# A linear-attention and feed-forward block on one core: the next slot's prelude moved between the states, with buffers of its own

### What is the reference?

```python
def _ssm_forward(hidden_states, z, ...):     # ctx (4, 512, 256) and layernorm(x) (4, 512, 512)
    x = jnp.einsum('ed,bld->bel', in_proj_w, hidden_states)
    ...                                      # causal convolution of 4 taps, per channel
    u = jax.nn.silu(xc + conv_b[None, :, None])
    x_dbl = jnp.einsum('ke,bel->bkl', x_proj_w, u)
    ...                                      # dt_lo, Bm, Cm: 16, 16 and 16 rows
    delta = jax.nn.softplus(jnp.einsum('er,brl->bel', dt_proj_w, dt_lo) + dt_proj_b[None, :, None])
    def step(state, xs):                     # 16 states for each of 512 channels, 512 steps
        d_t, B_t, C_t, u_t = xs
        dA = jnp.exp(d_t[..., None] * A)
        state = state * dA + (d_t * u_t)[..., None] * B_t[:, None, :]
        y_t = jnp.einsum('ben,bn->be', state, C_t)
        return (state, y_t)
    ...
    y = y + D[None, :, None] * u
    y = y * jax.nn.silu(z)
    return jnp.swapaxes(y, 1, 2)

x = x + ssm(ctx, layernorm(x))
x = x + ffn(layernorm(x))     # routed tokens only: rmsnorm, (wv, wo), rmsnorm, silu(gate) * up, down; FF 1408
x = x + xattn(layernorm(x))   # softmax over (ctx Wq)(ctx Wk)^T, applied to the columns of x
x = x + tern(layernorm(x))    # w1, w3, w2 quantised to -1, 0, 1 times a mean; hidden size 1365
```

### What does the change do?

ORDER is written anew for the slots with and without attention, the first, the ternary and the last one; items marked `<` belong to the slot before and `>` to the slot after. The prelude of the next slot now stands between states 8 and 15 and the end of the slot before (nend, head, y, a) between states 0 and 3. `delta`, `tmp1`, `lnw`, `dBu` (three instead of two, which now also takes the place of `hc`) and the stacked B and C rows have buffers of their own for this; `u` lives in `xin`, and the gated output in `a`. The products `attn` and `xattn` become two rounds each of the two misc banks. All slots form one straight program without loop and without barriers between phases. The new ORDER of the slots with attention stands for the others.

```diff
     "attention": """
-        q d0 d1 k ctxload l1g:0 hmid:0 l1:0 hmid:1 l1g:1 bdt l1:1 l1g:2 e0 l1:2 e1 l1d:0 l1g:3 dl0 l1:3 l1d:1
-        l1g:4 t0 l1:4 dl1 sp:0 l1d:2 e2 l1g:5 t1 sp:1 l1:5 l1d:3 e3 l1g:6 l1:6 l1d:4 t2 l1g:7 t3 sp:2 l1:7 acc0
-        hmid:2 l1d:5 l1g:8 nstart bc0 l1:8 zn l1d:6 h0 bc1 n:0 l1g:9 l1:9 h1 l1d:7 l1g:10 bc2 n:1 l1:10 bc3 n:2
-        l1d:8 l1x:10 l1d:9 bc4 n:3 z l1d:10 l1end x1load bc5 n:4 ffg:0 ff:0 ffg:1 ff:1 bc6 n:5 gate zload ffg:2
-        ff:2 ffd:0 bc7 n:6 bc8 n:7 ffg:3 ff:3 bc9 n:8 ffd:1 ffg:4 ff:4 bc10 n:9 ffd:2 ffg:5 bc11 n:10 ff:5 ffd:3
-        bc12 n:11 ffg:6 ff:6 ffd:4 bc13 n:12 ffg:7 ff:7 ffd:5 bc14 n:13 ffg:8 ff:8 ffd:6 bc15 n:14 ffg:9 ff:9
-        n:15 ffd:7 ffg:10 nend head:0 ff:10 ffd:8 ffx:10 y0 y1 head:1 ffd:9 ffd:10 >xp0 >xp1 ffend a0 a1 c0 c1
-        >conv:0 >conv:1 xattn x3 >score >attn >u""",
+        l1g:0 bc1 <nend n:0 l1:0 q l1g:1 <head:0 acc0 k ctxload l1:1 <y0 <y1 e0 l1d:0
+        bc2 n:1 <head:1 l1g:2 l1:2 e1 l1d:1 <a0 <a1 t0 l1g:3 bc3 n:2 l1:3 score at0 at1 hmid:0 e2 l1d:2 hmid:1 t1
+        l1g:4 l1:4 bc4 n:3 e3 hmid:2 t2 l1d:3 l1g:5 h0 h1 l1:5 l1d:4 bc5 n:4 t3 l1g:6 l1:6 l1d:5 l1g:7 l1:7
+        l1d:6 bc6 n:5 l1g:8 l1:8 l1d:7 l1g:9 l1:9 l1d:8 bc7 n:6 l1g:10 l1:10 ffg:0 l1x:10 l1d:9 ff:0 l1d:10 ffg:1
+        l1end x1load bc8 n:7 ff:1 ffg:2 ffd:0 ff:2 z ffg:3 bc9 n:8 ffd:1 ff:3 ffg:4 gate ff:4 ffd:2 >xp0 >xp1
+        bc10 n:9 ffg:5 ffd:3 ff:5 >conv:0 ffg:6 bc11 n:10 >conv:1 ffd:4 ff:6 ffg:7 >u ffd:5 bc12 n:11 >bdt ff:7
+        ffg:8 ffd:6 >dl0 >dl1 bc13 n:12 ff:8 >sp:0 ffg:9 ffd:7 ff:9 ffg:10 bc14 n:13 >sp:1 ff:10 ffd:8 ffx:10
...
 
...
-        xin = sb("xin", [P, KD, TAPS - 1 + T])
-        delta, du = sb("delta", [P, KD, T]), sb("du", [P, KD, T])
-        dBu = [sb(f"dBu{i}", [P, KD, T]) for i in range(2)]
-        hc = [sb(f"hc{i}", [P, KD, T]) for i in range(2)]
+        xin = sb("xin", [P, KD, T + 4])
+        edge = sb("edge", [P, KD, TAPS - 1])
+        delta, du = [sb(f"delta{i}", [P, KD, T]) for i in range(2)], sb("du", [P, KD, T])
+        dBu = [sb(f"dBu{i}", [P, KD, T]) for i in range(3)]
+        tmp1, lnw = sb("tmp1", [P, KD, T]), sb("lnw", [P, KD, T])
+        tmp2 = sb("tmp2", [P, 2, T])
         bcs = [sb(f"bcs{i}", [P, 2, T]) for i in range(3)]
         acc = sb("acc", [P, KD, T])
-        gz = sb("gz", [P, KD, T])
         carry = sb("carry", [P, KD, DS])
         x1 = [sb(f"x1_{i}", [P, NT, DM]) for i in range(2)]
...
-        split_b = [sb("b_hi", [96, T], BF16), sb("b_mid", [96, T], BF16), sb("b_stack", [96, T], BF16)]
...
 
-        cT, u2, qk, xc, tmp1, tmp2 = hc[0], hc[1], hc[0], dBu[0], dBu[1], acc
+        cT, u2, qk = tT, xin[:, :, 0:T], tmp1
         qT = qk[:, 0:2, :].rearrange("p a b -> p (a b)")
         kT = qk[:, 2:4, :].rearrange("p a b -> p (a b)")
-        prob = [gz[:, 2 * i:2 * i + 2, :].rearrange("p a b -> p (a b)") for i in range(2)]
+        gated = a[:, :, :].rearrange("p t n -> p (t n)").rearrange("p (c n) -> p c n", c=KD)
+
+        def prob(s, r):
+            return delta[(s + 1) % 2][:, 2 * (r % 2):2 * (r % 2) + 2, :].rearrange("p a b -> p (a b)")
...
-        def phase(slots, then=None):
+        def program(slots):
             sched = []
-            for slot, slot.next in zip(slots, slots[1:] + [then]):
+            for slot, slot.prev, slot.next in zip(slots, [None] + slots[:-1], slots[1:] + [None]):
                 sched += items_of(slot)
-            scans = [slot for slot in slots + [then] if slot and slot.ssm]
-
-            held = int(slots[0].ffn is not None)
...
                             last.then_inc(misc_ready, 1)
-                        elif kind == "attn":
-                            open_d(slot, kind)
+                        elif kind in ("at0", "at1"):
                             if before(i, "wvo"):
                                 pe.wait_ge(wvo_copied, KD + 1)
-                            for t in range(NT):
-                                for c in range(KD):
-                                    last = nc.tensor.matmul(D[t][:, :], tT[:, c, t * P:(t + 1) * P], wvo[:, c, :],
-                                                            start=(c == 0), stop=(c == KD - 1))
-                            last.then_inc(d_prod, 1)
+                            t = int(kind[2])
+                            for c in range(KD):
+                                last = nc.tensor.matmul(M[:, :], tT[:, c, t * P:(t + 1) * P], wvo[:, c, :],
+                                                        start=(c == 0), stop=(c == KD - 1))
+                            last.then_inc(misc_ready, 1)
                         elif kind in ("d0", "d1"):
...
                                 keep_state(n - 1, b)
                                 act.wait_ge(carried, kept(s, n - 1, b))
+                            elif n == 0 and slot.ssm[0] == 1:
+                                keep_state(DS - 1, b)
+                                act.wait_ge(carried, kept(s, DS - 1, b))
                             for j in range(2):
                                 e = 2 * b + j
-                                last = nc.scalar.activation(dA[b][:, j, :], delta[:, e, :], ACT.Exp,
+                                last = nc.scalar.activation(dA[b][:, j, :], delta[s % 2][:, e, :], ACT.Exp,
                                                             scale=negA[:, e * DS + n:e * DS + n + 1])
...
-                            if before(i, "u"):
-                                act.wait_ge(u_ready, before(i, "u"))
-                            act.wait_ge(delta_ready, s + 1)
+                            act.wait_ge(u_ready, s + 1)
+                            if s:
+                                act.wait_ge(y_ready, s)
                             for e in range(KD):
                                 last = nc.scalar.activation(acc[:, e, :], u2[:, e, :], ACT.Copy, scale=halfD[:, e:e + 1])
                             last.then_inc(acc0_ready, 1)
...
                             if n < DS - 1:
                                 decays(slot, s, n + 1)
+                            elif slot.next.ssm:
+                                decays(slot.next, s + 1, 0)
                         elif kind == "abs":
 
...
-                            ins.then_inc(d_free, 1)
+                                arrived(slot, f"at{t}")
+                                r = rnd[slot, f"at{t}"] % 2
+                                nc.vector.scalar_tensor_tensor(dbuf[:, t, :], MISC[r][:, :], r1[:, t:t + 1], bvo[:, :],
+                                                               ALU.mult, ALU.add).then_inc(misc_free[r], 1)
                         elif (kind, n) == ("hmid", 1):
 
...
-                            step(nc.vector.tensor_scalar(tmp2[:, :, :], tmp1[:, :, :], 1.0, -1.0, ALU.add, ALU.add))
-                            settle()
-                            step(nc.vector.tensor_tensor(tmp1[:, :, :], tmp1[:, :, :], tmp2[:, :, :], ALU.subtract))
+                            for c in (0, 2):
+                                part = tmp1[:, c:c + 2, :]
+                                step(nc.vector.tensor_scalar(tmp2[:, :, :], part, 1.0, -1.0, ALU.add, ALU.add))
+                                settle()
+                                step(nc.vector.tensor_tensor(part, part, tmp2[:, :, :], ALU.subtract))
+                                settle()
                         elif (kind, n) == ("sp", 2):
-                            settle()
-                            step(nc.vector.tensor_tensor(delta[:, :, :], delta[:, :, :], tmp1[:, :, :], ALU.add))
-                            settle()
-                            nc.vector.scalar_tensor_tensor(delta[:, :, :], xc[:, :, :], 0.0, delta[:, :, :], ALU.max,
+                            dl_b = delta[s % 2]
+                            settle()
+                            step(nc.vector.tensor_tensor(lnw[:, :, :], lnw[:, :, :], tmp1[:, :, :], ALU.add))
+                            settle()
+                            nc.vector.scalar_tensor_tensor(dl_b[:, :, :], dl_b[:, :, :], 0.0, lnw[:, :, :], ALU.max,
                                                            ALU.add).then_inc(delta_ready, 1)
+                        elif kind == "du":
                             dve.wait_ge(delta_ready, s + 1)
-                            nc.vector.tensor_tensor(du[:, :, :], delta[:, :, :], u2[:, :, :], ALU.mult)\
+                            if s:
+                                dve.wait_ge(dbu_ready, DS * s)
+                            nc.vector.tensor_tensor(du[:, :, :], delta[s % 2][:, :, :], u2, ALU.mult)\
...
-                                    nc.vector.tensor_tensor_scan(dA[b][:, j, :], dA[b][:, j, :], dBu[n % 2][:, e, :], first,
+                                    nc.vector.tensor_tensor_scan(dA[b][:, j, :], dA[b][:, j, :], dBu[k % 3][:, e, :], first,
                                                                  ALU.mult, ALU.add).then_inc(scan_done, 1)
                                 if b == 0:
```

(95 more changed lines are left out.)

153 lines of the change are left out of this document (78 added, 75 removed).

### What did one profiled run look like?

The page is one execution under the profiler, slowest core; times in us unless marked ns, Lnnn a source line. Parts: engine busy times, 40 slices in busy tenths (PEclk is TensorE's granted clock), DMA queues, the critical chain, the costliest instruction groups (busy, mean ns, idle before and its releaser), DMA issues. The chain is left out here.

```text
span 1671.2 us, 17209 instructions
## 1 busy us (share of the span) xinstructions
PE 1081.4 (65%) x5789; PEld 688.0 (41%) x5789; DVE 1101.4 (66%) x1967; ACT 793.7 (47%) x1696; POOL 749.6 (45%) x451
## 2 busy tenths in 40 slices
PE   3411474353957588666857687677856786667978
PEld 2200243221535345444634344444634454434745
DVE  6666648998487745886677646875777647874223
ACT  3665443332565436543564436543665355533232
POOL 0356305563048701783168503881278305861111
PEclk7755577566978899788978798788878897888989
DMA  9211011221000000100000000100000000000000
GB/s 347 69 66 40 10 38 45 76 60 35 1 1 26 1 12 2 35 17 0 1 25 1 1 15 1 51 1 0 1 26 1 1 1 1 26 1 1 1 1 26
DMA packets 20416, 44.33 MB, mean 27 GB/s; under 512 B 2090, under 2 KB 3626, under 8 KB 20324
## 3 DMA queue, kind: packets, MB, share of 16 engines
q1 hardware_dynamic: 20324, 43.18, 7.6%
HBM read 38.98 MB, written 4.19 MB: 26 GB/s over the span
## 5 line engine op out<-in xcount | busy, mean ns | idle before, releaser
L1274 POOL TENSOR_TENSOR arena<-arena 128x256 f16<-128x256 f32 (+1 forms) x176 | 130.3, 740 | 647.2 <-ACT arena L695 645.0
L1258 POOL TENSOR_TENSOR dBu<-du,bcs 128x1024 f32<-128x1024 f32 x128 | 303.4, 2370 | 200.1 <-ACT bcs L800 188.2
L687 ACT ACTIVATE DA<-delta,negA 128x256 f32<-128x256 f32 x512 | 223.3, 469 | 227.3 <-DVE hc L1082 223.4
L1267 POOL TENSOR_TENSOR acc<-acc,hc 128x1024 f32<-128x1024 f32 x128 | 304.7, 2380 | 18.6 <-DVE hc L1082 18.4
L1090 DVE SCALAR_TENSOR_TENSOR arena<-arena,GU 128x256 f32<-128x256 f32 (+1 forms) x176 | 73.7, 419 | 242.2 <-ACT arena L837 242.2
L1082 DVE TENSOR_TENSOR hc<-DA,bcs 128x512 f32<-128x512 f32 x256 | 177.1, 692 | 25.8 <-POOL acc L1267 5.1
L1074 DVE TENSOR_TENSOR_SCAN DA<-DA,carry,dBu 128x256 f32<-128x256 f32 x256 | 178.1, 742 | 3.8 <-POOL dBu L1258 3.8
L570 PE MATMUL M<-b_stack,sel 96*128 96x256 bf16 x256 | 62.0, 336 | 180.1 <-ACT bcs L800 160.8
L1074 DVE TENSOR_TENSOR_SCAN DA<-DA,dBu 128x256 f32<-128x256 f32 x256 | 162.6, 681 | 6.2 <-POOL dBu L1258 4.5
L472 PE MATMUL D<-wd_sb,arena 128*128 128x512 f16 x176 | 80.5, 457 | 131.6 <-POOL arena L1274 131.2
L617 PE MATMUL GU<-tT,wg_sb 128*128 128x256 f16 x352 | 110.1, 313 | 7.2 <-DVE arena L1094 6.5
(11 more groups left out here) (215 smaller groups left out, 2540.7 us busy)
## 6 DMA issues: line engine op xcount, KB each, us to landing
zst<-in_x SPq DMA_DIRECT2D x4, 1024.0 KB, 5.6
x<-in_x SPq DMA_DIRECT2D x8, 512.0 KB, 3.4
out_dram<-x SPq DMA_DIRECT2D x8, 512.0 KB, 2.8
wd_sb<-in_wd SPq DMA_DIRECT2D x1, 2560.0 KB, 24.4
arena<-in_w2T SPq DMA_DIRECT2D x10, 256.0 KB, 2.8
wg_sb<-in_wg SPq DMA_DIRECT2D x1, 2112.0 KB, 11.6
wu_sb<-in_wu SPq DMA_DIRECT2D x1, 2112.0 KB, 16.9
ctx_sb<-in_ctxT SPq DMA_DIRECT2D x4, 512.0 KB, 3.6
```

The source lines that it names most:

```text
L687: last = nc.scalar.activation(dA[b][:, j, :], delta[:, e, :], ACT.Exp, scale=negA[:, e * DS + n:e * DS + n + 1])
L1258: nc.gpsimd.tensor_tensor(dBu[n % 2][:, :, :], du[:, :, :], b, ALU.mult).then_inc(dbu_ready, 1)
L1267: nc.gpsimd.tensor_tensor(acc[:, :, :], acc[:, :, :], hc[n % 2][:, :, :], ALU.add)\
L1274: nc.gpsimd.tensor_tensor(pl[c % 3][0:m, :], pb[c % 3][0:m, :], ph[c % 3][0:m, :], ALU.subtract)\
```

### What were the times without the change?

| | |
|---|---|
| median of 3 runs | 1668.65 us (1666.67 to 1670.89) |
| profiled execution | 1672.95 us, span 1671.2 us |
| busy: PE, DVE, ACT, POOL | 1081.4, 1101.4, 793.7, 749.6 us |
| mean granted TensorE clock | 0.803 of full speed |
| instructions | 17209 |

### What was expected?

The prediction took the stretch after the states as the bound, then VectorE's total. Savings of 138 us over six slots and some 20 us between the first two took 1668.65 us less 158 us to 1510 us, range 1430 to 1610 us.

### Faster or slower?

Change in run time: +18.7%.

The changed kernel takes 1982.99 us (1976.05 to 1985.73, 4 runs) against 1669.77 us (median of 4 runs of the kernel before): 1.187 times the time of before, 95% interval 1.183 to 1.191. The last scan starts 299 us later, though the second slot's scans begin 57 us earlier, as the scans with a carry show, which the second slot is the first to have (the kernel before, then after; "first to last start"). In the views PE is TensorE, DVE VectorE, ACT ScalarE and POOL GpSimd.

A forecast was written before the change was run, and what follows sets the result against it.

The forecast's parts named there:

- at the 81% of the states a slot takes 158 us: Attention slots: VectorE's 128 us a slot, at the 81% busy share of the states, gives 158 us, 23 us less.
- serial chains: The 81 us after a slot's last scan: POOL's add, gating, transposes, normalisation, convolution and softplus bound the kernel there.
- the higher clock for TensorE: TensorE, busy 128 us a slot at clock 0.84, comes close to being the second limit and would need the higher clock.
- The 23 us a slot for the moved prelude: Next slot's prelude put between the states: a slot takes 158 us, 23 us less, over six slots.
- the forecast of 138 us: About six slots of 181 us: the saving of 23 us a slot, 138 us over all six.
- where I had put 20 off: Prelude between the first two slots: moving it gives some 20 us more.
- The 5 us a slot for VectorE's longer operations beside POOL's: Moved operations meet POOL's more often: 5 us a slot added to VectorE's 123 us, making 128 us.
- The way to a slower kernel that I named: Shared misc banks: a late reader holds back the states, 2 us on each of 128, giving 1767 us; slower 0.08.

### Why was the prediction wrong?

I forecast 1510 us, 158 us faster; the kernel became 313 us slower (1982.99 against 1669.77 us).

- **The main cause: down products one chunk too early in the lists.** Each feed-forward goes through its hidden values in 11 chunks, and a down product multiplies one chunk's hidden values by the second weight. The new order places it mostly one chunk behind the chunk, where the old one had two; the forecast had no term for that. The down product needs a value that POOL makes when it comes to the next chunk's item, behind 4.7 us of work for a state. TensorE takes its list in order and stands there, and behind it stand the next chunk's products and the B and C row of the next state, for which ScalarE, VectorE and POOL wait in turn: a loop of 13.3 us for one state and two chunks, in which VectorE has 4.2 us of scans and products. With only the down products moved one chunk later the changed kernel took 1793.8 us, 189 us less, and TensorE's waits at them fell from 349.2 to 77.5 us. With only the down products moved one chunk earlier, a kernel in the old order went from 1708.3 to 1920.1 us. I had read the new lists for what was moved, and had not compared the distance between the producer and the consumer of each pair.
- **Step "at the 81% of the states a slot takes 158 us": failed.** I divided VectorE's 128 us a slot by the share at which it was busy in the states. That share came from a stretch with about half of the slot's matmuls, in which POOL was as busy as VectorE (80.1 us against 79.2), so that VectorE was not all that the states were short of. The 81 us behind it (VectorE 51.7, TensorE 66.8 busy) held hardly a scan, but they held 346 matmuls, and I called them serial chains to be got rid of. They were the place where chunks and attention ran beside the prelude. The change put all of that among the states, and one such slot went from 174.0 to 235.4 us. I had also counted on the higher clock for TensorE; its mean granted clock fell from 0.803 to 0.765, and its busy time rose by 70 us.
- **The second cost: the attention's items among the first states.** A kernel with the later down products, with prelude and slot end in one piece each and all chunks among the states, took 1820.6 us; the old order on the same buffers, with chunks beside those pieces, 1708.3 us. In the first of the two, states 0 to 4 of a slot with cross-attention take 80 us against 31 in the second, and states 5 to 13, with twice the chunks of the second, 68 against 55. The first five states now stand in one list with the attention's products and the rounds of the softmax, each of which waits for the one before on another engine. The changed kernel itself has them at 82 us against 31 before. The place of the 112 us between the two kernels is read from their traces; no run moved these items alone.
- **The sum of the steps.** From the kernel before (1666.9 us beside those runs) to the old order on the new buffers 41 us were added, from there to all chunks and the attention among the states 112 us, spreading slot end and prelude took 27 us off, and the earlier down products added 189 us: 1983 us. Another order of the steps could share the time out otherwise.
- **The 23 us a slot for the moved prelude: wrong.** Put back in one piece between states 14 and 15, with nothing beside it, the prelude cost 37 us in all in the changed kernel, and 15 us with the later down products. Spreading it is a gain of that size over one bare piece; the forecast of 138 us was against the old place, with chunks beside it. The first slot, which has no feed-forward chunks, did gain, and more than I allowed: from its first scan to the second slot's took 148 us instead of 200, where I had put 20 off.
- **The 5 us a slot for VectorE's longer operations beside POOL's: about right.** VectorE's busy time rose 61.5 us over eight slots with 16 more instructions, 7.7 us a slot. The convolution's taps went from 481 to 781 ns each, which is 30 of these us.
- **The way to a slower kernel that I named: right in kind, wrong in place for the main cost.** I said one in-order chain could stall all, and put it on the two shared misc banks (two PSUM banks that hold the attention products, the prelude's rounds and each state's B and C row in turn), at 1767 us. With the old order of the items, and the attention products still in those banks, the kernel took 1708.3 us. So banks, buffers and straight program together cost 41 us in that order; which of them is open. The main stall was at the down products, whose code the diff does not touch. The second cost does stand where rounds of the attention and rows of the states follow one another in these banks; whether the banks or only the order of the items hold the rows back was not tried.
- **What was missed besides:** ScalarE changes its table more often with the new order. Its groups for that in the kernels before and after add up to 61 and 87 loads of 1283 ns, 33 us more on an engine whose results the others wait for. Here is the largest group before, then after:

```profile
L653 ACT ACT_TABLE_LOAD x22 | 28.2, 1283 | 0.4
```

```profile
L656 ACT ACT_TABLE_LOAD x35 | 44.9, 1283 | 0.6
```

They are not the main cause: the changed kernel with the down products one chunk later kept all 87 and took 189 us less, and in the old order, which has 61, the earlier down products alone cost 212 us. No run took the loads away, so what the 26 more cost of the span is open. The Trainium skill, page "ScalarE: Activation LUTs", section "What ACT_TABLE_LOAD costs", gives about 1283 ns for one load, and about 1380 ns more for a drain at each switch. The trace agrees on the load and not on the drain: in the changed kernel one load began at 1321.04 us, directly behind the activation before it, and the next activation at 1322.34 us, so that this switch took 1.3 us in all.

The waits of the loop show that engines hold to their lists. The Trainium skill, page "Perfetto Trace Analysis", section "Tensor Engine Instruction (MATMUL, LD_WEIGHTS)", calls the queues of ScalarE, VectorE and GpSimd strictly in order, and lets TensorE only draw weight loads ahead of running matmuls. The trace agrees: in the changed kernel TensorE stood 4.29 us at a down product that began at 1226.01 us, and no matmul of the next chunk ran in that time.

### What carries over to other kernels?

Where several engines go through one list in order, the distance in the list between a producer and its consumer on the next engine can count more than how busy any engine is: here one chunk of distance was worth 189 and 212 us. Before you rewrite such a list, write down for each pair (chunk and down product, row and state) how many items of the slowest engine between them stand ahead, and keep that number when you move the rest. A stretch in which the main operation rests is not idle: look at what the other engines do in it, and at where that goes when the stretch is closed. A chain of short rounds that go from engine to engine holds back what stands behind it in the list, so look twice before it is put among the items of the main loop.

### What did the runs show of the hardware?

- **VectorE beside POOL.** A TENSOR_SCALAR on 128x2 elements (`maskf`) took 228 ns each time in the kernel before, where it stands outside of the states, and 1395 ns in the mean of 8 after. Seven of these 8 started while POOL was adding a state's output (2.35 us), and ended within 0.05 us of that addition, as at 237.50 + 1.76 us beside POOL's 236.89 + 2.34 us; the eighth, with POOL idle, took 0.23 us. The scans kept their times (740 and 738 ns, and 681 in both without carry), and so did the product with the C row (692 ns). These two read one of their big operands from PSUM; the convolution's taps, which read both from SBUF, went from 481 to 781 ns, and back to 480 ns with the prelude in one piece, where POOL is nearly idle. The Trainium skill, page "GPSIMD Engine Reference", section "1. Specifications", says that the engine shares its SBUF interfaces with VectorE, and that instructions in a 2-port mode or with two inputs in SBUF are the ones that meet it. The trace agrees for the taps, the scans and the product.
- **The clock fell behind waits.** In the changed kernel, matmuls of 256 columns start 0.11 us apart before a wait of 4.29 us that ends at 1226 us, and 0.21 us apart behind it, until 1229 us; the granted clock is 1.00 of full speed from 1213 to 1221.6 us and 0.50 from 1226 to 1229 us, the levels of 2.4 and 1.2 GHz. It fell again behind the waits of 2.99 us (1239.26) and 4.35 us (1252.65), and not behind that of 1.62 us (1231.95). Over the span the same 5789 matmuls took 1151.4 us of busy time against 1081.4, at a mean granted clock of 0.765 against 0.803; with the down products one chunk later it was 1080.3 us at 0.781. In the old order on the new buffers the earlier down products took it from 1093.8 to 1146.3 us. So the busy time does not follow the mean clock of the span alone.
